# Gated-delta-rule layer and ternary FFN on one core: the front of a tile computed for both batch rows at once

**Profiler page.** The page is one execution under the profiler, slowest core; times in us unless marked ns, Lnnn a source line. Parts: engine busy times, 40 slices in busy tenths (PEclk is TensorE's granted clock), DMA queues, the critical chain, the costliest instruction groups (busy, mean ns, idle before and its releaser), DMA issues.

```text
span 4936.4 us, 158614 instructions
## 1 busy us (share of the span) xinstructions
PE 4172.5 (85%) x68224; PEld 3481.9 (71%) x68288; DVE 3910.6 (79%) x11146; ACT 2275.4 (46%) x5770; POOL 1100.5 (22%) x1133
## 2 busy tenths in 40 slices
PE   1888888888888888888888888888888988888565
PEld 1777777777777777777777777777777777777333
DVE  4788877887788878877888788887887787778576
ACT  2445444544444444544454445444444445444343
POOL 1222222222222222222222222222222222222100
PEclk9999999999999999999999999999999999999777
DMA  2000000000000000000000000000000000000133
GB/s 103 4 15 15 15 11 13 15 15 11 13 15 15 15 8 15 15 15 9 15 15 15 8 15 15 15 11 13 15 15 12 11 15 15 15 9 21 52 115 111
DMA packets 54810, 106.76 MB, mean 22 GB/s; under 512 B 10720, under 2 KB 10720, under 8 KB 53600
## 3 DMA queue, kind: packets, MB, share of 16 engines
q1 hardware_dynamic: 54112, 96.61, 5.7%
HBM read 63.04 MB, written 33.55 MB: 20 GB/s over the span
## 4 chain that ended last, share of the span: by engine, by line
DVE 42%; PE 42%; ACT 7%; issue 4%; DMA 3%; POOL 2%; SPq 0%; DVEq 0%; ACTq 0%; POOLq 0%
DVE cv L919 17%; PE bank L475 16%; PE bank L630 9%; PE bank L542 6%; DVE S L1051 5%; PE bank L600 3%; PE bank L586 3%; ACT cv L712 3%; PE bank L573 2%; DVE o L1059 2%; DVE uc L1020 2%; DVE qk L848 2%; DVE kdec L978 2%; DVE ys L1034 1%; DMA wq<-x_after_attention 1%
## 5 line engine op out<-in xcount | busy, mean ns | idle before, releaser
L919 DVE SCALAR_TENSOR_TENSOR cv<-raw,cw,cv 128x128 f32<-128x128 f32 x4608 | 1486.8, 394 | 651.8 <-ACT cv L712 651.7
L475 PE MATMUL bank<-xnh,wq 128*128 128x128 f16 x24576 | 1573.3, 222 | 286.5 <-DVE sse L904 114.9
L475 PEld LDWEIGHTS bank<-xnh,wq 128*128 128x128 f16 x24576 | 1413.9, 99 | 393.0 <-DVE sse L904 130.2
L750 ACT ACTIVATE pc<-bank 128x512 f32<-128x512 f32 x320 | 192.8, 602 | 872.3 <-PE bank L542 872.3
L1316 POOL TENSOR_TENSOR lc<-at,cst 128x512 f32<-128x512 f32 x320 | 436.8, 1374 | 302.1 <-DVE at L1002 295.5
L630 PE MATMUL bank<-wo,hT 128*128 128x512 f32 x1024 | 478.4, 622 | 2.3 <-DVE hT L1090 2.3
L712 ACT ACTIVATE cv<-bank,cw_now 128x128 f32<-128x128 f32 x1536 | 437.1, 371 | 91.3 <-DVE qk L848 88.3
L1337 POOL TENSOR_TENSOR orr<-ov,half_neg 128x4 f32<-128x4 f32 x128 | 131.9, 1030 | 1495.2 <-DVE ov L1079 1495.2
L707 ACT ACTIVATE raw<-bank,w_scale 128x512 f32<-128x512 f32 x384 | 264.7, 689 | 317.6 <-PE bank L475 317.6
L542 PEld LDWEIGHTS bank<-tc,lc 64*64 64x64 f32 x10240 | 324.5, 135 | 114.8 <-issue 49.5
L542 PE MATMUL bank<-tc,lc 64*64 64x64 f32 x10240 | 368.3, 221 | 15.8 <-POOL lc L1316 12.0
(11 more groups left out here) (165 smaller groups left out, 6373.3 us busy)
## 6 DMA issues: line engine op xcount, KB each, us to landing
xin<-in_L_attn_x SPq DMA_DIRECT2D x64, 256.0 KB, 2.9
xs<-in_L_attn_x SPq DMA_DIRECT2D x64, 256.0 KB, 2.7
x_after_attention<-xs SPq DMA_DIRECT2D x64, 256.0 KB, 2.0
wq<-x_after_attention SPq DMA_DIRECT2D x16, 1024.0 KB, 5.5
out<-wq SPq DMA_DIRECT2D x16, 1024.0 KB, 4.3
wq<-in_L_attn_W_qkvz SPq DMA_DIRECT2D x4, 2048.0 KB, 26.8
wo<-in_L_attn_W_out SPq DMA_DIRECT2D x1, 2048.0 KB, 8.3
wq<-in_L_ffn_weight SPq DMA_DIRECT2D x1, 1024.0 KB, 5.5
```

The costliest lines, as they stand in the source:

```text
L475: mm = pe.matmul(bank[BANK[name]][:, i * P:(i + 1) * P], wqh[:, k, h, wi, sel * D:(sel + 1) * D], xnh[:, xi, k, :], start=(k == 0 and wi + ...
L750: empty(f"LT{lev}", act.activation(pc[:, :, :], src, ACT.Copy))
L919: dve.scalar_tensor_tensor(out=c4, in0=src, scalar=cw[:, f + j, tap:tap + 1], in1=c4, op0=ALU.mult, op1=ALU.add).then_inc(s["conv_step"], 1)
```

**Starting point.**

| | kernel before |
|---|---|
| median of 3 runs | 4940.0 us |
| the profiled execution: its own time, and its span | 4938.36 us, 4936.4 us |
| PE busy, weight loads busy | 4172.5 us (85%), 3481.9 us (71%) |
| DVE busy | 3910.6 us (79%) |
| ACT busy | 2275.4 us (46%) |
| POOL busy | 1100.5 us (22%) |
| steady stretch 1560 to 2980 us: PE, DVE, ACT busy | 1260.13, 1155.08, 677.47 us of 1420 |
| granted TensorE clock in that stretch, and in the FFN stage (4700 to 4936 us) | 0.99, 0.77 |
| the chain of waits over the span, by engine | DVE 42%, PE 42%, ACT 7%, issue 4%, DMA 3%, POOL 2% |
| from one first state update (L1051) to the next, on the chain | 2015.89 to 2085.08 us: 69.2 us a tile |
| front of the first tile, with nothing beside it | 101.5 to 149.0 us |
| FFN stage | 4637 us to the end |

**Computes.**

```python
def attention(x):                                    # x is the layer-normed input
    qkvz = (x @ W_qkvz).reshape(B, T, 8, 4 * 128)    # q, k, v, z of every head
    b_, a_ = x @ W_ba
    q, k, v = silu(causal depthwise convolution with 4 taps over time of q, k, v)
    beta = sigmoid(b_)
    g = -exp(A_log) * softplus(a_ + dt_bias)
    q, k = l2norm(q) * 128 ** -0.5, l2norm(k)
    # per chunk of 64 steps:
    g = cumsum(g)
    decay = tril(exp(g_i - g_j))
    tri = tril((k * beta) @ k.T * decay, -1)
    Tm = inverse(eye + tri)
    v_new, k_cum = Tm @ (v * beta), Tm @ (k * beta * exp(g))
    # scan over the chunks, with a state S of 128 x 128 for each head:
    v_n = v_new - k_cum @ S
    out = (q * exp(g)) @ S + tril(q @ k.T * decay) @ v_n
    S = S * exp(g_last) + (k * exp(g_last - g)).T @ v_n
    h = norm_weight * out * rsqrt(mean(out ** 2) + eps) * silu(z)
    return h @ W_out
x = x + layernorm(attention(layernorm(x)))
xn = layernorm(x) * ln_gamma + ln_beta
gamma = max(abs(xn))                                 # over the whole tensor
y = clip(xn * 128 / gamma) @ ternary(W_ffn)
x = x + layernorm(y * scale)
```

**Patch.** The front is done for both batch rows at once, so that a projection matmul has 256 moving columns, and a convolution step 256 elements a partition. It is split into two parts: part 0 is spread over `main` of the even tile, part 1 over that of the odd tile of the pair before. A group of projections is now two heads for two rows, the same 512 columns. Part 0 and part 1 of the first pair both come before the first `main`. The three halo columns that each chunk's convolution needs, which POOL copied once a tile for all heads, are copied by ACT for each group, by three small copies. Sums of gates and squared lengths use banks 5 and 2; the banks 0 and 1 alternate between the other users. The tanh is written to where the SiLU ends up, and the buffers of raw and convolved projections are rings of three groups. Fm, the decay matrix times a coefficient, shares its buffer with its source. In the FFN stage the loads and stores have five buffers. The diff, cut to its core:

```diff
-RING = 3
+RING = 5
...
-GROUPS = ["k0", "k1", "q0", "q1", "v0", "v1", "z0", "z1"]
-FIRST_TILE = {"q0": 0, "q1": 4, "k0": 8, "k1": 12, "v0": 16, "v1": 20, "z0": 24, "z1": 28}
-
-
-USES = {
-    0: ["xT", "k0", "gsum", "q0", "v0", "z0"],
-    1: ["gates", "k1", "gmat", "q1", "ss_k", "v1", "ss_q", "z1"],
-    2: ["hT0", "hT1", "y"],
-    3: ["TR1", "TR2", "TR3", "TR4", "aw0", "aw1"],
-    4: ["kT0", "scores0", "kS0", "dSodd0", "kS1", "dSodd1"],
-    5: ["kT1", "scores1", "qS0", "qS1"],
-    6: ["vT0", "UR", "dSeven0", "dSeven1"],
-    7: ["vT1", "LT1", "LT2", "LT3", "LT4", "LT5", "w0", "w1"],
-}
-BANK = {name: bank for bank, names in USES.items() for name in names}
...
+PARTS = [["k0", "k1", "k2", "k3", "q0", "q1", "z0", "z1"], ["q2", "q3", "v0", "v1", "v2", "v3", "z2", "z3"]]
+CONVS = 6
+FIRST_HEAD = {f"{kind}{p}": k * H + 2 * p for k, kind in enumerate("qkvz") for p in range(NP)}
+
+
+def bank_uses(tiles):
+
+    n_tiles = 2 * tiles
+    uses = [[] for _ in range(8)]
+    count = 0
+    for t in range(tiles):
+        for name in ["xT0", "xT1", "gates"] + PARTS[0] + PARTS[1]:
+            uses[count % 2].append((name, t))
+            count += 1
+    uses[2] += [("ss0", 0), ("ss1", 0)]
+    uses[5] += [("gsum", 0), ("gmat0", 0), ("gmat1", 0)]
+    for n in range(n_tiles):
+        t, b = divmod(n, 2)
+        more = t + 1 < tiles
+        if n > 0:
+            uses[2] += [("hT1", n - 1), ("y", n - 1)]
+        if more:
+            uses[2] += [(f"ss{b}", t + 1)]
+        uses[2] += [("hT0", n)]
+        uses[3] += [(name, n) for name in ("TR1", "TR2", "TR3", "TR4", "aw0", "aw1")]
+        uses[4] += [(name, n) for name in ("kT0", "scores0", "kS0", "dSodd0", "kS1", "dSodd1")]
+        uses[5] += [("kT1", n), ("scores1", n)]
+        if more:
+            uses[5] += [(name, t + 1) for name in (("gsum",), ("gmat0", "gmat1"))[b]]
+        uses[5] += [("qS0", n), ("qS1", n)]
+        uses[6] += [(name, n) for name in ("vT0", "UR", "dSeven0", "dSeven1")]
+        uses[7] += [(name, n) for name in ("vT1", "LT1", "LT2", "LT3", "LT4", "LT5", "w0", "w1")]
+    uses[2] += [("hT1", n_tiles - 1), ("y", n_tiles - 1)]
+    return {use: (k, i) for k in range(8) for i, use in enumerate(uses[k])}
...
-        xin = sb("xin", [P, C])
+        xin = sb("xin", [P, B, C])
-        raw = sb("raw", [P, NCONV, HALO + P])
+        raw = sb("raw", [P, 3, 2, B, NCH, HALO + CH])
-        cv = sb("cv", [P, 2, NCH, 4, CH])
-        th = sb("th", [P, 2, 4 * P])
+        cv = sb("cv", [P, 3, B * NCH, 2, CH])
+        Fm = g_rhs
...
-        def tiles_of(run, front, main, tail, meanwhile=lambda: None, piece=0):
+        def tiles_of(front, main, tail, between=lambda: None, meanwhile=lambda: None, piece=0):
 
             nothing = iter(())
-            for _ in front(0, 0, 0):
+            for _ in front(0, 0):
                 pass
-            main(0, 0, 0, front(1, 0, 1), nothing)
-            if TILES > 1:
-                for t in range(TILES - 1):
-                    main(t * 2 + 1, t, 1, front(t * 2 + 2, t + 1, 0), tail(t * 2, 0))
-                    main(t * 2 + 2, t + 1, 0, front(t * 2 + 3, t + 1, 1), tail(t * 2 + 1, 1))
-            main(N - 1, TILES - 1, 1, nothing, tail(N - 2, 0))
+            between()
+            for _ in front(0, 1):
+                pass
+            for n in range(N):
+                t, b = divmod(n, 2)
+                main(n, t, b, front(t + 1, b) if t + 1 < TILES else nothing, tail(n - 1, 1 - b) if n > 0 else nothing)
...
-        xt2 = reuse(RING * GT * C).rearrange("p (s j c) -> p s j c", s=RING, j=GT)
+        held = reuse(3 * GT * C).rearrange("p (s j c) -> p s j c", s=3, j=GT)
+        late = qk_words[:, 0:2 * GT * C].rearrange("p (s j c) -> p s j c", s=2, j=GT)
+        xt2 = [held[:, 0], held[:, 1], held[:, 2], late[:, 0], late[:, 1]]
...
+            for t in (1, 2):
+                if t < TILES:
+                    load(t)
+            for n in range(N - 2):
+                t, b = divmod(n, 2)
+                if b == 1 and t + 3 < TILES:
+                    load(t + 3)
+                store(n, t, b)
...
@@ PE, front @@
+                for i, name in enumerate(PARTS[part]):
+                    if part == 0 and i == 0:
+                        after_all(pe, "x_low", t)
+                    until_free(pe, name, t)
+                    for j in range(2):
+                        sel, h = divmod(FIRST_HEAD[name] + j, H)
                         for k in range(KC):
 
                             for wi, xi in ((0, 0), (0, 1), (1, 0)):
-                                mm = pe.matmul(bank[BANK[name]][:, i * P:(i + 1) * P],
-                                               wqh[:, k, h, wi, sel * D:(sel + 1) * D], xnh[:, xi, k, :],
+                                mm = pe.matmul(bank_of(name, t)[:, j * B * P:(j + 1) * B * P],
+                                               wqh[:, k, h, wi, sel * D:(sel + 1) * D], xnh[:, xi, k, :, :],
                                                start=(k == 0 and wi + xi == 0), stop=(k == KC - 1 and wi == 1))
-                        if i == 1:
+                        if j == 0:
                             yield
-                    fill(name, mm)
-                    if name == "v0":
-                        lengths("ss_k", 1)
-                    if name == "z0":
-                        lengths("ss_q", 2)
-                    yield
-                    if name == "k1":
-
-
-                        after_all(pe, "gate_g", n)
-                        until_free(pe, "gsum", n)
-                        for i, m in enumerate((tri_bd, ones_bd)):
-                            for hp in range(2):
-                                pe.matmul(bank[0][half(hp), i * NU:(i + 1) * NU], m[half(hp), half(hp)],
-                                          log_g[half(hp), :], start=True, stop=True)
-                        for i, m in enumerate((head0, head1[:, :])):
-                            for side in range(2):
-                                mm = pe.matmul(bank[0][half(side), (2 + i) * NU:(3 + i) * NU], m[:, half(side)],
-                                               log_g[:, :], start=True, stop=True)
-                        fill("gsum", mm)
-
-                        after_all(pe, "g_rhs", n)
-                        until_free(pe, "gmat", n)
-                        pe.matmul(bank[1][:, :], ones_bd, g_rhs[:, :, :], start=True, stop=False)
-                        fill("gmat", pe.matmul(bank[1][:, :], ident_bf[:, :], neg_bf[:, :, :], start=False, stop=True))
+                    fill(name, t, mm)
+                    if i == 4:
+                        lengths((0, 1))
+                    if i == 6:
+                        lengths((2, 3))
+                    yield
+                    if part == 0 and i == 1:
+                        sums()
                         yield
-                yield
+                    if part == 1 and i in (1, 3):
+                        matrix(i // 2)
+                        yield
...
@@ ACT, front @@
+                for i, name in enumerate(PARTS[part]):
+                    yield
+                    k = CONVS * part + i
                     if name[0] != "z":
-                        until_filled(act, name, n)
-                        f = FIRST_TILE[name]
-                        cp = act.activation(raw[:, f:f + 4, HALO:], bank[BANK[name]][:, :].rearrange(
-                            "p (i t) -> p i t", i=4), ACT.Copy, scale=w_scale[:, 0:1])
-                        if n > 0 or i > 1:
-                            after(act, "silu_ready", n, i - 1)
-                        for j in range(4):
-                            cp = act.activation(cv[:, i % 2, :, j, :], bank[BANK[name]][:, j * P:(j + 1) * P].rearrange(
-                                "p (c t) -> p c t", c=NCH), ACT.Copy, scale=cw_now[:, f + j:f + j + 1])
-                        empty(name, cp)
+                        f = FIRST_HEAD[name]
+                        until_filled(act, name, t)
+                        after(act, "conv_step", t, 6 * (k - 2))
+                        kept = border[:, f:f + 2, :, :].rearrange("p i b t -> p (i b) t")
+                        halo = raw[:, k % 3, :, :, :, 0:HALO].rearrange("p i b c t -> p (i b) c t")
+                        src = bank_of(name, t)[:, :].rearrange("p (u t) -> p u t", t=P)
+                        act.activation(halo[:, :, 0, :], kept, ACT.Copy).then_inc(s["halo_ready"], 1)
+                        act.activation(halo[:, :, 1, :], src[:, :, CH - HALO:CH], ACT.Copy, scale=w_scale[:, 0:1])
+                        act.activation(raw[:, k % 3, :, :, :, HALO:].rearrange("p i b c t -> p (i b c) t"),
+                                       bank_of(name, t)[:, :].rearrange("p (u t) -> p u t", t=CH), ACT.Copy,
+                                       scale=w_scale[:, 0:1])
+                        after(act, "silu_ready", t, k - 2)
+                        for j in range(2):
```

(173 more changed lines are left out.)

529 lines of the change are left out of this document (250 added, 279 removed).

**Estimate beforehand.** It took PE and DVE to release each other in turn in the steady part, each 42% of the chain. 4940 less 280 net there and 50 in the FFN stage gave 4610 us; predicted 4600, range 4470 to 4770.

**After the run.** Change in run time: -3.6%.

The changed kernel takes 4761.2 us (median of 4 runs, 4756.24 to 4770.05) against 4939.1 us (median of 4 runs) for the kernel before: ratio 0.9643, 95% interval 0.9626 to 0.966, so 178 us faster. The profiled executions have spans of 4936.4 us before and 4768.3 us after; the second is the slowest of its four runs.

A forecast was written before the change was run, and what follows sets the result against it.

The forecast's parts named there:

- Convolution, 8 us of DVE work a tile, 4 on the chain: DVE's convolution, steady tiles: 36 steps of about 419 ns take 15 us instead of 23, some 4 saved on the chain.
- Projections, 2 us a tile, nearly all bounding: PE's projections: half as many matmuls, of 117 ns, save 2 us of 24 a tile, nearly all limiting the time.
- 5 us off a tile, 310 in all: Steady part: a tile falls from 69.2 to 64 us, so sixty-two steady tiles save 310 us.
- ACT's small copies: ACT between projection and convolution: 18 more copies a tile, some 4 us, part delaying DVE; 2 us of launches go.
- First front and last tiles, 30 us against: Start and end: exposed first front adds about 40 us, a second tile without front only loses overlap; net saving about 280.
- FFN stage, 50 us: FFN stage: five buffers remove load-after-store waits of 4.25 and 5.55 us until DVE binds at 12.4 of 17.8 a group.

**Why the prediction was only partly right.**

The forecast was 4600 us, 340 faster, with a range of 4470 to 4770. Measured: 4761 us, 178 faster. Direction and main mechanism held, but the gain is about half of the forecast, and the range holds the time by only 9 us, with luck: it was wide enough for several sizes that were off. The main cause of the gain is the convolution on DVE, with half as many steps of twice the length. With steps of 128 elements alone put back, in the otherwise changed kernel, it took 4938.3 us, 177 more than the changed kernel: the whole difference to the kernel before was gone.

- **Convolution, 8 us of DVE work a tile, 4 on the chain.** The mechanism was right, both sizes were too high. The forecast took 0.75 ns an element from the mean lengths of two operations of the same kind (394 ns with 128 elements, 682 with 512), added 96 ns for 128 elements more to a busy time of 323, and got 419 ns a step. Measured were 482 ns by busy time. The mean of 394 ns was no good base: it holds some steps of up to 1375 ns, while the median is 346 ns. The median of the longer steps is 476 ns, so the second 128 elements cost 130 ns, 1.0 ns each. By the Trainium skill, "VectorE: DVE Perf Modes", section "Mode 1× (REGULAR) — the baseline", with the 0.96 GHz of its section "Specifications", one result leaves a cycle, an estimate of 133 ns for 128 elements. The trace agrees with 130. The operation on 512 elements lies below that line (682 ns, 206 more for 256 elements), for a reason that no run shows. DVE lost 5.8 us of work a tile, and 4.5 of them came back when the short steps alone were put back. That cost 177 us over some 62 tiles with a front beside them, 2.9 a tile.
- **Projections, 2 us a tile, nearly all bounding.** This step was wrong. The forecast set 64 ns, a busy time over instructions, against 53 ns for 128 more columns, and so gave each launch 11 ns. The chain had the better number all along: 24 matmuls of 128 columns took 1.45 us. In the changed kernel 12 of 256 columns take 1.42 us, so 12 launches less save 0.03 us, 2.5 ns each. That is 0.5 us a tile, and the matmuls of 128 columns put back alone cost 29.6 us. Within such a piece the matmuls start 56 and 109 ns apart. The Trainium skill, "TensorE: Matmul & The Clock Gate", section "Wait — 56ns, not 53.3ns?", gives a matmul at full clock a fixed cost of about 2.5 ns beside its columns. The trace agrees, with 2.5 ns and with 56 ns for 128 columns. Nor was PE's work nearly all bounding when much of it went: with one of the three products of the projections left out, 7.0 us a tile, the changed kernel took 4631.2 us, only 2.0 us a tile less.
- **5 us off a tile, 310 in all.** The period fell from 70.0 to 67.8 us only, about 136 us over 62 tiles. Besides the two sizes, the forecast left out what the new order of banks costs. The second transpose of x waits 2 us for DVE to empty a bank with the last SiLU of the pair before, and in 22 of 30 pairs the scores behind that wait run at 1.2 GHz. With that SiLU moved ahead of kdec (the scaling of the keys), and nothing else, the kernel took 4731.3 us, 30 less, and no scores were slow. The forecast spoke of work and banks, and did not ask who holds the bank that the next pair's first operation needs. PE's busy time hardly fell, from 4172.5 to 4150.8 us over the whole kernel.
- **ACT's small copies.** The forecast had 18 a tile, 4 us. They are there, at means of 215 to 288 ns each, but ACT's total busy time fell from 2275.4 to 2201.5 us, since the wider copies and the once-a-pair work save more. What they cost in waits was not measured alone.
- **First front and last tiles, 30 us against.** The first update of the state came 15.9 us later and not 40, but the last but one tile now also runs without a front, in some 52 us, so it is shorter by 18, as much as the start is longer. The forecast called that exchange a net loss, and it was about nil.
- **FFN stage, 50 us.** The mechanism was right: store and load left the chain, and what follows the last update of the state takes 29.9 us less. With three buffers for load and store put back alone the kernel took 4788.7 us, 27.5 more. The size was off because DVE at 12.4 us a group never became the limit; a group takes 15.6 us, with ACT, PE and DVE in turn.

What is argued and not shown: the effects of undoing single parts (177 us for the short convolution steps, 30 for the narrow matmuls and 27.5 for the three buffers) come to more than the 178 us of the whole. If such effects add up, the rest of the change costs some 55 us net. About 30 of these are the wait at the pair's start. Where the others lie, in ACT's copies, in the longer second half of each pair or in the rest of the bank order, no run separates.

**What to carry to other kernels.**

When operations of two batches are merged, price the launch that disappears from the chain's own pieces (count and length of a back-to-back run), not from busy time over instructions or from mean lengths: here 2.5 ns on PE, but 126 ns on DVE (290 us of busy time for 2304 steps more). An engine that is busy 90% of the time need not set the pace: look at how far the period moves when its work is cut. Here 7.0 us less PE work a tile gave 2.0. Before renumbering a shared ring of banks, ask for each first user of a new round who empties its bank and at which place in that engine's order.

**What the runs showed of the hardware.**

A wait of TensorE can cost twice. In these kernels, of about the same matmul work or less, more idle time of PE came back partly as a slower granted clock. One minus the clock, times the span, is the time lost to it:

| kernel | time us | mean clock | (1 - clock) x span, us | PE busy us |
|---|---|---|---|---|
| before | 4940 | 0.971 | 143 | 4172.5 |
| before, one product left out | 4835 | 0.935 | 314 | 3890.6 |
| changed | 4761 | 0.964 | 172 | 4150.8 |
| changed, convolution steps of 128 | 4938 | 0.952 | 237 | 4216.2 |
| changed, last SiLU earlier | 4731 | 0.970 | 142 | 4128.6 |
| changed, one product left out | 4631 | 0.946 | 250 | 3802.9 |

In the changed kernel a stretch of 2 us, in which PE worked for 0.38 us, was followed by 3.4 us at half clock. Of 30 such waits of 1.95 us, one in a pair, 22 were followed by slow scores and 8 were not. It was unexpected that taking out one of the three products of the projections, some 450 us of matmul work, would shorten kernels in which PE was busy 85 to 87% of the span by only 100 us (the kernel before) and 130 us (the changed one).
